# Recommendation tower: middle rounds written out, second and third layer moved within the round

### What does this kernel compute?

```python
e = jnp.stack([tbl_0[ids[:, 0]], ..., tbl_25[ids[:, 25]]], axis=1)
combined = jnp.concatenate([e, r_dense_x[:, None, :]], axis=1)      # 2048 x 27 x 128
interact = jnp.einsum('bfd,bgd->bfg', combined, combined)
z = interact[:, _TRIU_I, _TRIU_J]                                    # 351 pairs a sample
h = jnp.concatenate([z, r_dense_x], axis=1)                          # 479
h = jnp.maximum(h @ W_top1 + b_top1, 0.0)                            # 512
h = jnp.maximum(h @ W_top2 + b_top2, 0.0)                            # 256
y = h @ W_top3                                                       # 1
```

### What does the change do?

The lists: `AFTER` (second layer, third layer, splitting the dense vectors) stood at the end of a round, interleaved with the second tile's sample transposes. Now the second layer's two blocks stand among the three groups of row transposes, and the third layer and the dense split after the second half lookup and Gram product of `AHEAD`. In the last round, too, the second layer goes among the rows, and the third layer and dense split right behind them. The loops over rounds 1 to 6 become Python loops, so that these rounds are six copies of the instructions with constants in the waits. This is done on all five engines.

```diff
--- before.py
+++ after.py
@@ -186,17 +186,16 @@
         NEXT = LP * DS
         pairs, layer1s = of(-1, "pairs", range(N_P)), of(-1, "layer1", range(M1))
         layer2s, layer3s = of(-1, "layer2", range(M2)), of(-1, "layer3", range(TILES_PER_CHUNK))
-        AFTER = layer2s + layer3s + of(0, "dense parts")
         START = (rows_of(0, 0) + both(2) + rows_of(0, 1) + of(0, "dense vector") + pairs[:2]
                  + both(3) + pairs[2:] + both(4))
         for r in range(GR):
             START += layer1s[r:r + 1] + grams_of(0, r)
-        ROWS = between(rows_of(1, 0) + rows_of(1, 1) + rows_of(1, 2), samples_of(0, 0))
+        ROWS = between(rows_of(1, 0) + layer2s[:1] + rows_of(1, 1) + layer2s[1:] + rows_of(1, 2), samples_of(0, 0))
         AHEAD = []
         for r in range(GR):
-            AHEAD += look_up(r // 2, r % 2, 1) + grams_of(1, r)
+            AHEAD += look_up(r // 2, r % 2, 1) + grams_of(1, r) + (layer3s + of(0, "dense parts") if r == 1 else [])
         AHEAD += looked_up(0, 1) + looked_up(1, 1)
-        ROUND = START + ROWS + AHEAD + between(AFTER, samples_of(0, 1))
+        ROUND = START + ROWS + AHEAD + samples_of(0, 1)
 
         split = lambda first, last: of(0, "split", range(first, last))
         fetch = lambda *n: of(0, "fetch", n)
@@ -207,11 +206,11 @@
         FIRST = (FILL + grams_of(0, 0) + weights(0) + grams_of(0, 1) + weights(1) + fetch(2, 3) + grams_of(0, 2)
                  + rows_of(1, 0) + grams_of(0, 3) + weights(2) + weights(3) + fetch(4, 5)
                  + between(rows_of(1, 1) + weights(4) + weights(5) + rows_of(1, 2), samples_of(0, 0))
-                 + AHEAD + samples_of(0, 1))
+                 + [step for step in AHEAD if step[0] >= 0 and step[1] != "dense parts"] + samples_of(0, 1))
 
         own = lambda steps: [(chunk + 1, *step) for chunk, *step in steps]
         late = samples_of(0, 1)
-        LAST = START + between(ROWS, AFTER)
+        LAST = START + ROWS + layer3s + of(0, "dense parts")
         for r in range(GR):
             LAST += grams_of(1, r) + of(0, "layer1 step", [N_P], [r])
         LAST += (
@@ -305,7 +304,7 @@
             load_next_ids_bc(1, 0)
             load_next_dense(0)
             load_next_idx(1, 0)
-            with sp.Fori(1, CHUNKS - 1) as i:
+            for i in range(1, CHUNKS - 1):
                 load_next_idx(0, i)
                 load_next_ids_bc(0, i)
                 load_next_ids_bc(1, i)
@@ -339,7 +338,7 @@
 
             for s in range(TILES_PER_CHUNK):
                 gather_tile(0, s, first=True)
-            with pool.Fori(1, CHUNKS) as i:
+            for i in range(1, CHUNKS):
                 for s in range(TILES_PER_CHUNK):
                     gather_tile(i, s)
 
@@ -482,7 +481,7 @@
             take_round(0, [0, 1], first=True, steps=FIRST)
             pe.wait_ge(raw_w_split, len(WEIGHTS))
             pe.wait_ge(weights_loaded, 16 * 2)
-            with pe.Fori(1, CHUNKS - 1) as i:
+            for i in range(1, CHUNKS - 1):
                 take_round(i, [-1, 0, 1])
             take_round(CHUNKS - 1, [-1, 0], steps=LAST)
 
@@ -587,7 +586,7 @@
                 dve.sem_inc(tower_evac[b])
             dve.sem_inc(pads_ready)
             take_round(0, [0, 1], first=True, steps=FIRST)
-            with dve.Fori(1, CHUNKS - 1) as i:
+            for i in range(1, CHUNKS - 1):
                 take_round(i, [-1, 0, 1])
             take_round(CHUNKS - 1, [-1, 0], steps=LAST)
 
@@ -692,7 +691,7 @@
                 act.sem_inc(gram_evac[b])
             take_round(0, [0, 1], first=True, steps=FIRST)
             act.wait_ge(weights_loaded, 16 * 2)
-            with act.Fori(1, CHUNKS - 1) as i:
+            for i in range(1, CHUNKS - 1):
                 take_round(i, [-1, 0, 1])
             take_round(CHUNKS - 1, [-1, 0], steps=LAST)
 
```

### What does the profiler show before the change?

How to read it: one execution, slowest core, us unless ns; L and a number is a source line. 1 busy time by engine, 2 the same in 40 slices (tenths; PEclk the granted TensorE clock), 3 DMA queues, 4 the chain that set the end, 5 groups by cost and what they waited for, 6 DMA issues and landing times.

```text
span 389.8 us, 15565 instructions
## 1 busy us (share of the span) xinstructions
PE 340.1 (87%) x6320; PEld 316.6 (81%) x6320; DVE 293.1 (75%) x1157; ACT 148.9 (38%) x257; POOL 255.3 (65%) x263
## 2 busy tenths in 40 slices
PE   0387757899999999999999999999999999999857
PEld 0386646798899988898899989898889989999746
DVE  5499965999497959898597959796887959853241
ACT  2355035243414433343434342443334341444412
POOL 5777777778777787777777777767676777600000
PEclk9999997999999999999999999999999999999969
DMA  5957453232122421244113421243123312200000
GB/s 113 331 192 173 127 145 102 61 97 64 50 58 70 97 52 54 54 109 80 50 54 78 102 65 48 64 93 82 47 54 81 97 47 54 69 0 5 3 0 3
DMA packets 25401, 30.42 MB, mean 78 GB/s; under 512 B 7744, under 2 KB 19520, under 8 KB 25376
## 3 DMA queue, kind: packets, MB, share of 16 engines
q0 software_dynamic: 8192, 16.79, 16.0%
q1 hardware_dynamic: 14224, 11.10, 11.7%
q10 hardware_dynamic: 2960, 2.17, 2.2%
HBM read 30.03 MB, written 0.01 MB: 77 GB/s over the span
## 4 chain that ended last, share of the span: by engine, by line
PE 63%; DVE 21%; issue 6%; ACT 5%; DMA 3%; SPq 0%; ACTq 0%; DVEq 0%
PE tr_ps L361 26%; DVE onehot L523 16%; PE gram_ps L386 11%; PE tr_ps L372 6%; PE tower_ps L408 6%; PE tower_ps L409 4%; PE tower_ps L410 4%; DMA work<-in_lookup_tbl 3%; ACT vecs L597 3%; DVE table_lo L492 3%; PE tower_ps L464 2%; ACT work L600 1%; DVE pairs_lo L492 1%; PE tr_ps L408 1%; DVE work L538 1%
## 5 line engine op out<-in xcount | busy, mean ns | idle before, releaser
L335 POOL DMA_INDIRECT rows<-in_tbl,idx x256 | 254.5, 994 | 84.0 <-issue 75.3
L523 DVE TENSOR_SCALAR onehot<-ids_bc,row_no 128x256 fp32r<-128x256 int16 x640 | 197.6, 382 | 6.6 <-PE tr_ps L361 3.4
L361 PE MATMUL tr_ps<-onehot,table_hi 128*128 128x256 f32 x640 | 163.6, 294 | 24.7 <-DVE table_lo L492 18.7
L361 PE MATMUL tr_ps<-onehot,table_lo 128*128 128x256 f32 x640 | 157.1, 284 | 0.0
L361 PEld LDWEIGHTS tr_ps<-onehot,table_hi 128*128 128x128 f32 x640 | 123.1, 192 | 30.2 <-issue 20.1
L361 PEld LDWEIGHTS tr_ps<-onehot,table_lo 128*128 128x128 f32 x640 | 123.3, 193 | 0.0
L597 ACT ACTIVATE vecs<-tr_ps 128x512 f32<-128x512 f32 (+1 forms) x80 | 68.5, 879 | 82.1 <-PE tr_ps L361 71.7
L597 ACT ACTIVATE work<-gram_ps 128x208 f32<-128x208 f32 x64 | 34.9, 545 | 89.6 <-PE gram_ps L386 89.3
L538 DVE STREAM_TRANSPOSE work<-work 128x32 f32<-128x32 f32 x416 | 53.8, 195 | 12.5 <-ACT work L597 11.3
L386 PE MATMUL gram_ps<-vecs 128*26 128x26 f32 x4096 | 54.3, 191 | 5.6 <-issue 3.9
L386 PEld LDWEIGHTS gram_ps<-vecs 128*26 128x26 f32 x4096 | 44.6, 103 | 17.3 <-issue 5.0
(11 more groups left out here) (55 smaller groups left out, 250.0 us busy)
## 6 DMA issues: line engine op xcount, KB each, us to landing
work<-in_lookup_tbl SPq DMA_DIRECT2D x8, 512.0 KB, 5.3
rows<-in_tbl,idx POOLq DMA_INDIRECT x256
ids_bc<-in_lookup_ids SPq DMA_DIRECT2D x7, 384.0 KB
ids_bc<-in_lookup_ids SPq DMA_DIRECT2D x7, 256.0 KB
dense_next<-in_x_cols SPq DMA_DIRECT2D x8, 128.0 KB
raw_w<-in_lookup_tbl SPq DMA_DIRECT2D x2, 512.0 KB, 9.3
raw_w<-in_w_rows ACTq DMA_DIRECT2D x3, 256.0 KB, 5.0
ids_bc<-in_lookup_ids ACTq DMA_DIRECT2D x2, 256.0 KB
```

What stands on the lines that cost most here:

```text
L335: pool.indirect_dma_start(out=rows[s][:, f, :], out_offset=None, in_=tables[IN_SLOT[f]][:, :], in_offset=bass.IndirectOffsetOnAxis(ap=idx[ ...
L361: last = nc.tensor.matmul(tr_ps[n % 2][:, t, 0:NCOL], part[:, 2 * p + t, d * KD + k, :], onehot[:, step % RING, k, t, :], start=first_k an ...
L523: made = nc.vector.tensor_scalar(onehot[:, step % RING, k, t, :], ids_bc[:, 2 * p + t, :], row_no[:, d * KD + k:d * KD + k + 1], None, ALU ...
```

### How long did it take before?

| | |
|---|---|
| median of 3 | 392.11 us (391.74 to 392.73) |
| profiled execution | 391.63 us, span 389.8 us |
| TensorE busy | 340.1 us (87%) |
| VectorE busy | 293.1 us (75%) |
| ScalarE busy | 148.9 us (38%) |
| GpSimd busy | 255.3 us (65%) |
| granted TensorE clock, mean | 0.982 |
| instructions on the engines | 15565 |
| instruction queues | 19 packets, 0.31 MB and 6 packets, 0.05 MB |

### What was predicted before the run?

TensorE was taken as the busy engine in middle rounds, losing short waits. A net loss of 3.6 to 5.4 us in six rounds, plus up to 4 us where VectorE paces, was summed to about 5 us: 397 us, between 390.5 and 401.5 us.

### Faster or slower?

New time over old: 0.986, so faster.

The changed kernel takes 386.66 us (median of 4 runs, 385.21 to 387.26) against 391.93 us; the ratio is 0.986, with a 95% interval of 0.983 to 0.989. In a second comparison it took 387.27 us against 391.47 us, ratio 0.990 (0.985 to 0.995). It is faster, by 1.0 to 1.4%; 397 us was forecast. The mean granted clock of TensorE in the profiled executions was 0.969, and 0.982 before, so the clock does not bring the gain.

A forecast was written before the change was run, and what follows sets the result against it.

The forecast's parts named there:

- the price of moving the second and third layer within a middle round: TensorE in the six looped rounds: a net loss of 0.6 to 0.9 us a round, 3.6 to 5.4 us in six.
- writing the rounds out would do nothing: Loops over the middle rounds: priced at nothing, as TensorE's multiplications run on through their waits with nothing shown between them.
- What the moved blocks cost at the new place: Middle of a round: second layer 3.1 us, third 1.0 us, less the 0.75 us wait filled: 3.1 to 3.4 us.
- What they save at the old place: Last Gram product to the next round's second: 23.7 us with the blocks, 21.2 us in round 1, saving 2.5 us.
- The new wait: Ahead of a round's first transposes: TensorE waits for ScalarE, 1.25 us as in round 1 of the kernel before.
- That VectorE would pace TensorE: Sixteen one-hots take 4.27 us in round 1, 5.00 us later: up to 0.7 us a round, up to 4 us.
- The last round was held even: Last round, outside the six looped ones: neither gain nor loss from the change.
- The rival that the prediction named: Constants free the sequencers, VectorE runs ahead, new waits shrink: 388 us or so, 385 us at most; faster had 0.2.
- the two old waits: TensorE at the last rows' transposes, 0.75 us, and ahead of each third layer, 0.56 us: 1.3 us a round saved.

The follow-up runs named there:

- the splits done twice: The changed kernel with VectorE's subtraction for the first two blocks of pairs repeated in rounds 1 to 6 into an unread spare tile: 389.75 us, ratio 0.996.

### Why was the prediction wrong?

The direction was wrong: 397 us were forecast and 386.66 us measured. The step that failed is the price of moving the second and third layer within a middle round. The prediction had them save 2.5 us at the round's end and cost 3.1 to 3.4 us in its middle, a loss; measured, they saved 3.2 us (0.3 us of it came only with the written-out loops) and cost 2.54 us, a gain of 0.7 us in each of six rounds. The second step that failed is that writing the rounds out would do nothing.

The main cause of the gain is that the second layer's two blocks now fill TensorE's waits for ScalarE between the rows' transposes. With the second layer moved behind the rows instead of among them, in six rounds, the kernel took 390.74 us and the gain was gone. Moving the third layer adds nothing that can be told: with that layer back at the round's end in six rounds the kernel took 385.66 us.

But this gain is reached in full only together with the written-out loops: the new order in hardware loops took 0.997 of the time before (0.995 to 0.999), the written-out loops in the old order 0.997 (0.995 to 0.999), and both together 0.986 (0.983 to 0.989) and, once more, 0.990 (0.985 to 0.995). The parts' sum would be 0.994, which is outside the first interval and just inside the second; 0.994 of 391.07 us is 388.7 us, and the eight runs of the changed kernel took 388.40 us or less. That the two bring more together than apart is likely, not settled.

Point by point:

- **What the moved blocks cost at the new place was put too high: 3.1 to 3.4 us, measured 2.54 us.** The error is the wait that they fill. The prediction took 0.75 us, as the row ahead of the last transposes shows it. That is only the idle time after the modelled end of a merged row of twelve transposes. By starts, the three groups of transposes took 2.91 us before (145.50 to 148.41), and without waits they need 0.84, 0.36 and 0.35 us, together 1.55 us, so the wait was 1.36 us. Rows and second layer together now take 4.58 us, and 1.67 us of that are new; the third layer adds 0.92 us.
- **What they save at the old place was put too low: 2.5 us, measured 3.2 us** (2.9 us with the loops kept). The new order's price there was read from round 1 of the kernel before, 21.2 us. But VectorE came late into that round from the first one: its sample transposes began 2.97 us after the start of the last Gram product (75.75 to 78.72), and in rounds 2 to 6 of the changed kernel 1.4 to 1.7 us after it. From that Gram product to the first-layer blocks, round 1 took 17.3 us before; in the changed kernel round 1 takes 18.0 us, and the later rounds, in the same order, 15.7 to 16.2 us. The one round that stood in the same order was no fair sample of it.
- **The new wait came as forecast, and costs little.** 1.25 us were forecast ahead of a round's first transposes, and 1.35 to 1.6 us appeared, 8.8 us in all. It is large in the list of waits, but VectorE paces this stretch: with the third layer run inside that wait the wait fell to 4.0 us and the time stayed at 385.66 us. The wait shown was not the limit.
- **Writing the rounds out was priced at nothing, as TensorE shows no gaps for it; it was the wrong engine to look at.** The loop's cost is VectorE's, whose stretch from the sample transposes to the third pairs takes 14.7 us looped and 14.1 to 14.4 us written out in the new order. In the old order little of that reaches TensorE: its stretch from the last Gram product to the first-layer blocks got 0.1 us shorter when the loops were written out, and 0.3 us in the new order. The waits for VectorE ahead of the first-layer blocks in the new order are 3.6 us looped and 0.4 us written out.
- **That VectorE would pace TensorE was right in kind,** and the size, up to 0.7 us a round, was too high. With 0.65 us of VectorE work added to the stretch, 0.54 us landed on TensorE and the kernel took 389.75 us against 387.27 us.
- **The last round was held even.** From its second tile's transposes on it takes 31.4 and 31.5 us in the two kernels that keep its old order, and 30.1 to 30.9 us in the six that have the new one, so 0.4 to 1.4 us of the gain is its.

The rival that the prediction named, 388 us by constants in the waits, was right in part. VectorE does run ahead, and with the new order in place the written-out loops take the ratio from 0.997 to 0.990 or 0.986. In the old order they bring a quarter of the gain, 389.86 us against 391.07 us. The waits for ScalarE, which it let shrink, did not: they are 8.7 us looped and 8.8 us written out. Its number was added up from the two old waits as they are shown, 0.75 and 0.56 us, and not from the loop's cost, so that it came near is partly luck.

### What carries over to other kernels?

Measure a wait by the starts of the instructions around it, less what the same instructions take where nothing holds them; the idle time printed behind a merged, pipelined row was 0.75 us here, and the wait 1.36 us. Before the same order is priced by an earlier round that has it, look whether all engines enter that round as they would enter the later ones. And when the order of one engine is tightened, the overhead of the next engine, a loop's too, which was nearly free until then, gets a price.

### What did the runs show of the hardware?

The length of sixteen one-hots on VectorE has two levels while GpSimd issues its gathers, near 5.00 us and 4.27 us, and the short one goes with one gather instruction of GpSimd that takes 4.7 us in place of 0.94 us. GpSimd's timeline in the changed kernel, where VectorE made its sixteen from 134.20 us on in 4.27 us:

```profile
133.35 0.94 POOL L334 DMA_INDIRECT rows<-in_tbl,idx  x1 [0.30 <-issue]
134.60 4.70 POOL L334 DMA_INDIRECT rows<-in_tbl,idx  x1 [0.30 <-issue]
139.60 0.94 POOL L334 DMA_INDIRECT rows<-in_tbl,idx  x1 [0.30 <-issue]
```

The long gather ends 0.83 us after VectorE's sixteenth one-hot (139.30 and 138.47 us). In round 5 of the same execution the gathers kept their 0.94 us, and VectorE took 5.00 us for the same sixteen. It is not slower throughout there: taken one by one, twelve of them last 0.33 to 0.34 us as in the fast round, and four last 0.48 to 0.55 us, one beginning within each gather. So in one case GpSimd stands still until VectorE has made all sixteen, and in the other VectorE stands still for some 0.2 us in each gather: 0.7 us of VectorE a round hang on it. The profiled execution of the kernel before has two rounds of the first kind (1 and 2), the changed kernel's four, the written-out loops in the old order five, the looped new order two, the third layer at the end all six, and the splits done twice none.

The page "SBUF — State Buffer" of the Trainium skill, section "SBUF: two separate sides", calls the ports that VectorE and GpSimd share an exclusive lock, taken by a GpSimd instruction and by a VectorE instruction in a two-port mode or with two inputs in SBUF (the latter only against a GpSimd instruction that reads SBUF): whoever starts first holds it for the whole instruction and "the other fully blocks". The 4.70 us gather looks like that. The 0.94 us gathers differ in part: VectorE stands still for 0.2 us of one, not for the whole of it. No run here shows whether these one-hots, with a single tensor input, are in such a mode. What decides who stands still was not tried, and whether it is part of why the runs of one kernel here lie up to 4.4 us apart is open.

The turn of the hardware loop costs VectorE about 0.45 us in the new order: 0.52 to 0.55 us between the starts of the copy and of the next one-hots, against 0.09 to 0.10 us written out.
